# An adaLN block on one core: prologue by halves of the tokens, weights of the second head pair earlier

### Which function is being tuned?

```python
mod = (silu(c) @ wmod).reshape(1, 6, 1, -1)
sa, ca, ga, sb, cb, gb = (mod[:, i] for i in range(6))
ga, gb = sign(ga) * max(|ga|, 0.25), sign(gb) * max(|gb|, 0.25)
h = layernorm(x) * (1 + ca) + sa
h = h * rsqrt(mean(h * h) + 1e-6) * norm_w            # in attention
Q, K, V = (h @ W.T + h @ A.T @ B.T / 16 for W, A, B in q, k, v)
Q, K = rope(Q), rope(K)
out = softmax(Q @ K.T / sqrt(128) + window_mask) @ V
x = x + ga * (h_in + out @ wo.T + out @ oA.T @ oB.T / 16)
x = x + gb * moe(layernorm(x) * (1 + cb) + sb)
```

### Which lines change?

The tokens are loaded in two halves behind the modulation's first columns, and the normalisation runs by halves. Per block of 128 tokens, two instructions of VectorE now make `(x - mean) * (1 + ca)` and `* rstd + sa`, where there were a normalisation of the block (on VectorE for one half, on ScalarE for the other) and a product and a sum per half. The low-rank products of the first pair are made straight from the unsplit float32 matrices. The first four projections stand ahead of the rest of the modulation on TensorE; the folds of the second pair's weights stand after the fourth projection's rotation, and their lo parts move from VectorE to GpSimd, as does the gating of the first output weights. Loads are reordered to match. The diff, cut to its core:

```diff
 FILL_AT_6 = {e: j for j, e in enumerate(e for e in FILL_AT if e[0] != "G")}
 
-AHEAD = ([("G", m) for m in range(3)]
-         + [("Q", 0), ("Q", 1), ("V", 0), ("Q", 2), ("Q", 3), ("V", 1), ("Q", 4), ("Q", 5), ("V", 2),
-            ("Q", 6), ("Q", 7), ("V", 3), ("P", 0), ("G1", 0), ("G1", 1), ("G1", 2)])
+AHEAD = [("G", 0), ("G", 1), ("G", 2), ("Q", 0), ("Q", 1), ("Q", 2), ("Q", 3), ("V", 0), ("P", 0),
+         ("G1", 0), ("G1", 1), ("G1", 2), ("V", 1), ("Q", 4), ("Q", 5), ("V", 2), ("Q", 6), ("Q", 7),
+         ("V", 3)]
...
@@ -283,8 +282,10 @@
 
         @block.sync
         def _(sp):
-            sp.dma_start(x_sb[:, :, :], x.rearrange("(b p) d -> p b d", p=128)).then_inc(ld_x, 16)
             sp.dma_start(wm_sb[:, :, 0:2 * D], w_mod[:, :, 0:2 * D]).then_inc(ld_mod_a, 16)
+            for b in range(0, NB, 4):
+                sp.dma_start(x_sb[:, b:b + 4], x[b * 128:b * 128 + 512].rearrange(
+                    "(b p) d -> p b d", p=128)).then_inc(ld_x[b // 4], 16)
 
             def load_pair(p, slot):
                 sp.dma_start(w_raw[:, slot], w_qkv[bass.ds(p, 1)].rearrange("o p k n -> (o p) k n")) \
@@ -303,21 +304,23 @@
                     .then_inc(v_moved[slot], 16)
                 sp.dma_start(v_off[64:128, slot, :], v_sb[0:64, slot, :]).then_inc(v_moved[slot], 16)
 
+            sp.dma_start(lora_all_raw, lora_all).then_inc(ld_lora_all, 16)
             load_lora(0)
+            load_pair(0, 0)
+            sp.dma_start(id_sb[:, :], ident).then_inc(ld_id, 16)
+            sp.dma_start(nw_sb, norm_w).then_inc(ld_norm, 16)
+            for dst, src in ((cos_sb[:, :], cos_t), (sin_sb[:, :], sin_t)):
+                sp.dma_start(dst, src).then_inc(ld_tab, 16)
+            sp.wait_ge(filled, 3)
+            load_lora(1)
             sp.dma_start(wm_sb[:, :, 3 * D:5 * D], w_mod[:, :, 3 * D:5 * D]).then_inc(ld_mod_b, 16)
-            load_pair(0, 0)
             for at in (2 * D, 5 * D):
                 sp.dma_start(wm_sb[:, :, at:at + D], w_mod[:, :, at:at + D]).then_inc(ld_mod_c, 16)
-            sp.dma_start(id_sb[:, :], ident).then_inc(ld_id, 16)
-            for dst, src in ((nw_sb, norm_w), (tie_sb, tie), (gw_sb, gate_w)):
+            load_pair(1, 1)
+            load_wo(0, 0)
+            load_wo(1, 1)
+            for dst, src in ((tie_sb, tie), (gw_sb, gate_w)):
                 sp.dma_start(dst, src).then_inc(ld_small, 16)
-            for dst, src in ((cos_sb[:, :], cos_t), (sin_sb[:, :], sin_t)):
-                sp.dma_start(dst, src).then_inc(ld_tab, 16)
-            sp.wait_ge(lora_lo, 1)
-            load_lora(1)
-            load_wo(0, 0)
-            load_pair(1, 1)
-            load_wo(1, 1)
...
+            pool.wait_ge(h_normed, NB)
+            for m in range(1, 3):
+                lo_of_weights(pool, m + 1, 0, m)
             pool.wait_ge(all_hi, 1)
             pool.tensor_tensor(out=lora_c[64:96], in0=lora_all_raw[64:96],
                                in1=lora_c[64:96].bitcast(f32), op=ALU.subtract).then_inc(all_lo, 1)
             pool.wait_ge(all_lo, 1)
-            pool.wait_ge(lora_hi, 1)
-            pool.tensor_tensor(out=lora_p[32:64], in0=lora_raw[32:64],
-                               in1=lora_p[32:64].bitcast(f32), op=ALU.subtract).then_inc(lora_lo, 1)
-            pool.wait_ge(lora_lo, 1)
+            lo_of_lora(2)
+            rotate(ahead("Q", 1), 1, 0)
+            rotate(ahead("Q", 3), 3, 0)
             for m in range(3):
-                lo_of_weights(pool, m + 1, 0, m)
+                lo_of_weights(pool, m + 4, 1, m)
+            pool.wait_ge(rotated, 8)
             pool.wait_ge(mod_ready, 3)
             pool.memset(v_off[0:64, :, 0, :], 0.0).then_inc(zeroed, 1)
             pool.wait_ge(zeroed, 2)
-            for n in range(1, 8, 2):
-                rotate(ahead("Q", n), n, 0)
+            rotate(ahead("Q", 5), 5, 0)
+            rotate(ahead("Q", 7), 7, 0)
+            pool.wait_ge(mod_kept, 4)
+            gate_wo(pool, ahead("P", 0), 1, 0)
             lo_of_wo(1, 0)
...
+            lo_of_lora(3)
...
+            squares(0)
+            root(0)
+            hi_of_weights(ahead("G", 0), 0, 0)
+            hi_of_weights(ahead("G", 1), 0, 1)
+            act.wait_ge(ld_norm, 16)
+            hi_of_h(0)
+            hi_of_h(1)
+            squares(1)
+            root(1)
+            hi_of_weights(ahead("G", 2), 0, 2)
+            act.wait_ge(ld_lora_all, 16)
+            act.activation(lora_c[:, :], lora_all_raw, ACT.Copy).then_inc(all_hi, 1)
+            split_lora_hi(1, None)
+            hi_of_h(2)
+            hi_of_h(3)
             act.wait_ge(squared, NB)
-            for kind, n in AHEAD[3:]:
-                if kind == "V":
-                    keep_values(ahead(kind, n), n, 0)
+            keep_values(ahead("V", 0), 0, 0)
             for m in range(3):
                 hi_of_weights(ahead("G1", m), 1, m)
+            for n in range(1, 4):
+                keep_values(ahead("V", n), n, 0)
             hi_of_wo(1, 0)
             split_lora_hi(2, FILLS_AHEAD)
...
+            for half in range(2):
+                dve.wait_ge(ld_x[half], 16)
+                mean_and_variance(x_sb, range(4 * half, 4 * half + 4), 8 * half)
...
+                dve.wait_ge(rows_kept, 2)
+                for b in range(4 * half, 4 * half + 4):
+                    dve.scalar_tensor_tensor(out=res[:, b], in0=x_sb[:, b],
+                                             scalar=mean_var[:, b, 0:1], in1=mod_a[:, 1],
+                                             op0=ALU.subtract, op1=ALU.mult).then_inc(h_scaled, 1)
...
+                for b in range(4 * half, 4 * half + 4):
+                    dve.wait_ge(h_scaled, b + 1)
+                    dve.scalar_tensor_tensor(out=res[:, b], in0=res[:, b], scalar=rstd[:, b:b + 1],
+                                             in1=mod_a[:, 0], op0=ALU.mult, op1=ALU.add) \
+                        .then_inc(h_done, 1)
...
+            invert(slice(0, 4), 1)
+            scale_h(0)
+            shift_h(0)
+            invert(slice(4, NB), 2)
+            scale_h(1)
+            mean_square(0)
+            fold(ahead("G", 0), 16, 0, 0)
+            normalise_h(0)
+            shift_h(1)
+            fold(ahead("G", 1), 16, 0, 1)
+            lo_of_weights(dve, 1, 0, 0)
+            lo_of_h(0)
+            lo_of_h(1)
+            mean_square(1)
+            fold(ahead("G", 2), 16, 0, 2)
+            normalise_h(1)
             dve.wait_ge(ld_tab, 32)
-            for n in range(8):
-                turn(ahead("Q", n), n // 2, n)
+            turn(ahead("Q", 0), 0, 0)
+            lo_of_h(2)
+            turn(ahead("Q", 1), 0, 1)
+            lo_of_h(3)
+            turn(ahead("Q", 2), 1, 2)
+            turn(ahead("Q", 3), 1, 3)
+            dve.wait_ge(mod_ready, 2)
+            dve.tensor_copy(mod_c[:, 0], bank[2][:, 0:KD])
+            dve.tensor_scalar(out=mod_c[:, 1], in0=bank[2][:, KD:2 * KD], scalar1=1.0, scalar2=None,
+                              op0=ALU.add).then_inc(cols_kept, 1)
             fold_wo(ahead("P", 0), 16, 0)
             for m in range(3):
                 fold(ahead("G1", m), 16, 1, m)
-            gate_wo(dve, ahead("P", 0), 1, 0)
-            for m in range(3):
-                lo_of_weights(dve, m + 4, 1, m)
+            turn(ahead("Q", 4), 2, 4)
+            turn(ahead("Q", 5), 2, 5)
+            keep_gates()
+            turn(ahead("Q", 6), 3, 6)
+            turn(ahead("Q", 7), 3, 7)
+            dve.wait_ge(ld_mask, 16)
...
+            pe.wait_ge(ld_lora_all, 16)
+            pe.wait_ge(ld_lora, 16)
+            for m in range(3):
+                of = ahead("G", m)
+                pe.wait_ge(of[1], of[2])
                 for k in range(KD):
-                    last = pe.matmul(bank[3][:, j:j + 1], wm_sb[:, k, col:col + 128],
-                                     sil_c[:, k:k + 1], start=k == 0, stop=k == KD - 1)
-            last.then_inc(mod_ready, 1)
-            pe.wait_ge(all_lo, 1)
-            lora(ahead("G", 0), 1, 0)
-            lora(ahead("G", 1), 1, 1)
-            pe.wait_ge(ld_mod_c, 32)
-            modulation(bank[1][:, 0:D], 2 * D, D)
-            modulation(bank[1][:, D:2 * D], 5 * D, D).then_inc(mod_ready, 1)
-            lora(ahead("G", 2), 1, 2)
+                    at = m * 256 + k * 128
+                    last = pe.matmul(of[0][:, k * 256:k * 256 + 256], lora_all_raw[0:32, at:at + 128],
+                                     lora_raw[0:32, m * 256:m * 256 + 256], start=True, stop=True)
+                last.then_inc(filled, 1)
...
             turn_h(0)
             turn_h(1)
+            pe.wait_ge(w_lo_done, 1)
+            pe.wait_ge(h_lo, 2)
+            project(ahead("Q", 0), 0, 0)
+            project(ahead("Q", 1), 0, 1)
             turn_h(2)
+            turn_h(3)
+            pe.wait_ge(w_lo_done, 2)
+            project(ahead("Q", 2), 0, 2)
+            project(ahead("Q", 3), 0, 3)
+            pe.wait_ge(ld_mod_b, 16)
+            for j in range(2 * KD):
```

(158 more changed lines are left out.)

4 lines of the change are left out of this document (removed).

### What does the profiler show before the change?

One profiled execution on the slowest core, in us unless ns is written; L12 is line 12 of the kernel. 1 busy time (PEld: TensorE's weight loads), 2 busy tenths in 40 slices (PEclk: granted clock), 3 DMA queues, 4 the chain that ended last, 5 costly groups with the idle time before them and its releaser, 6 DMA issues.

```text
span 484.9 us, 10309 instructions
## 1 busy us (share of the span) xinstructions
PE 439.1 (91%) x3809; PEld 385.1 (79%) x3809; DVE 294.7 (61%) x520; ACT 253.6 (52%) x696; POOL 229.3 (47%) x176
## 2 busy tenths in 40 slices
PE   1689599999999999999999999777698999999994
PEld 0468489889888889888888888766587888888884
DVE  4997957567566566666665665524557444554453
ACT  3641556466566466566466455364575545445441
POOL 2326895555555555555554553201244555645641
PEclk9859799999999999999999999978799999999999
DMA  8910510430420510510600300700021432333311
GB/s 240 355 42 1 142 62 1 99 106 1 115 85 0 130 70 0 138 62 0 161 39 0 82 1 2 207 29 5 23 75 52 140 105 85 113 99 96 109 55 43
DMA packets 17161, 38.45 MB, mean 79 GB/s; under 512 B 2353, under 2 KB 8625, under 8 KB 16625
## 3 DMA queue, kind: packets, MB, share of 16 engines
q1 hardware_dynamic: 16880, 37.73, 26.7%
q10 hardware_dynamic: 256, 0.39, 0.3%
HBM read 29.21 MB, written 1.05 MB: 62 GB/s over the span
## 4 chain that ended last, share of the span: by engine, by line
PE 78%; DVE 11%; ACT 5%; issue 2%; DMA 2%; SPq 0%; POOL 0%; DVEq 0%; ACTq 0%; POOLq 0%
PE bank L1050 52%; PE bank L1293 7%; PE bank L1209 6%; PE bank L1184 6%; PE bank L1195 3%; DMA lora_raw<-in_lora_pairs 2%; DVE o_lo L908 2%; PE bank L1221 2%; ACT probs L620 1%; PE bank L1068 1%; PE bank L1278 1%; DVE w_lo L256 1%; DVE rot_b L781 1%; DVE rot_a L783 1%; DVE q_t L813 1%
## 5 line engine op out<-in xcount | busy, mean ns | idle before, releaser
L1050 PE MATMUL bank<-hi_t,w_hi 128*128 128x512 f32 x240 | 98.6, 411 | 8.8 <-DVE w_lo L256 5.7
L1050 PE MATMUL bank<-lo_t,w_hi 128*128 128x512 f32 x240 | 96.2, 401 | 0.0
L1050 PE MATMUL bank<-hi_t,w_lo 128*128 128x512 f32 x240 | 95.2, 397 | 0.0
L462 POOL TENSOR_TENSOR w_lo<-w_raw,w_hi 128x640 fp32r<-128x640 f32 x28 | 44.2, 1580 | 72.6 <-ACT w_hi L599 72.4
L620 ACT ACTIVATE probs<-probs,neg_max 128x128 f32<-128x128 f32 x128 | 49.6, 391 | 38.3 <-DVE neg_max L899 38.3
L1050 PEld LDWEIGHTS bank<-hi_t,w_hi 128*128 128x128 f32 x240 | 46.6, 194 | 18.2 <-issue 10.6
L1050 PEld LDWEIGHTS bank<-hi_t,w_lo 128*128 128x128 f32 x240 | 46.4, 193 | 10.6
L1050 PEld LDWEIGHTS bank<-lo_t,w_hi 128*128 128x128 f32 x240 | 46.7, 194 | 6.7
L550 ACT ACTIVATE v_sb<-bank 128x512 f32<-128x512 f32 x32 | 19.0, 593 | 56.9 <-PE bank L1050 56.9
L634 ACT ACTIVATE o_norm<-bank,row_inv 128x128 f32<-128x128 f32 x128 | 34.8, 381 | 24.8 <-PE bank L1209 24.8
L399 POOL TENSOR_TENSOR q_t<-rot_a 128x512 f32<-128x512 f32 x16 | 20.6, 1287 | 50.5 <-DVE rot_a L783 49.5
(11 more groups left out here) (152 smaller groups left out, 1198.7 us busy)
## 6 DMA issues: line engine op xcount, KB each, us to landing
w_raw<-in_w_up SPq DMA_DIRECT2D x28, 320.0 KB, 3.0
w_raw<-in_w_qkv SPq DMA_DIRECT2D x8, 768.0 KB, 6.0
v_off<-v_sb SPq DMA_DIRECT2D x8, 512.0 KB, 5.9
v_off<-v_sb SPq DMA_DIRECT2D x8, 448.0 KB, 4.0
wo_raw<-in_w_down SPq DMA_DIRECT2D x28, 128.0 KB, 2.1
lora_raw<-in_lora_pairs SPq DMA_DIRECT2D x9, 384.0 KB, 4.5
wo_raw<-in_w_o SPq DMA_DIRECT2D x8, 256.0 KB, 5.9
x_sb<-in_x SPq DMA_DIRECT2D x1, 1024.0 KB, 6.5
```

The lines of the kernel that those rows point to most:

```text
L462: pool.tensor_tensor(out=w_lo[:, s % 2, 0, 0:UPW], in0=raw_up(s), in1=w_hi[:, s % 2, 0, 0:UPW].bitcast(f32), op=ALU.subtract) \
L1050: last = pe.matmul(dst, lhs(a, at), rhs(b, at), start=n == 1, stop=n == 3 * len(contraction), **more)
```

### What were the times without the change?

| | |
|---|---|
| time, median of 3 runs (lowest to highest) | 489.42 us (487.27 to 489.68) |
| the profiled execution's own time | 486.66 us |
| its span in the trace | 484.9 us |
| TensorE (PE) busy | 439.1 us, 91% of the span |
| VectorE (DVE) busy | 294.7 us, 61% |
| ScalarE (ACT) busy | 253.6 us, 52% |
| GpSimd (POOL) busy | 229.3 us, 47% |
| PE, DVE, POOL busy in 0 to 10 us | 0.00, 3.01, 0.52 us |
| PE, DVE, POOL busy in 10 to 20 us | 8.90, 9.14, 4.68 us |
| PE, DVE, POOL busy in 20 to 30 us | 4.08, 9.66, 4.44 us |
| PE, DVE, POOL busy in 50 to 60 us | 4.29, 9.52, 8.09 us |
| PE, DVE, POOL busy in 60 to 70 us | 10.00, 6.55, 9.92 us |
| granted clock of TensorE, 20 to 30, 40 to 50, 50 to 60 us | 0.67, 1.00, 0.72 |

### What happened to the run time?

About level: a run takes 0.47% less time than it did.

The changed kernel takes 485.6 us (median of 20 runs, 482.55 to 487.78), the kernel before 488.02 us (20 runs beside them, 485.3 to 489.68). The ratio is 0.9953 with a 95% interval of 0.993 to 0.9976: 0.47% faster, some 2.4 us, a third of the 7.3 us forecast (which started from 489.42 us, a median of three runs). The time lies inside the range given, 477 to 487.5 us, and the gain in the case "within 0.5%", which had a chance of 0.13.

What follows compares the result with a forecast made beforehand. The prediction took TensorE to bound the kernel once the steps run, so the gain was its steady stream's earlier start: -2.5 - 5.7 - 1.6 + 2.5 = -7.3 us, giving 482 us, range 477 to 487.5.

Steps and rivals of the forecast that it cites:

- within 0.5%: Whole kernel: the outcome that the time changes by no more than 0.5% either way, given a chance of 0.13.
- An earlier start of the projections: Prologue on TensorE: the first projection was to start near 23 us instead of 30.1, 7 us earlier.
- Scores near 47.5 us: End of the prologue on TensorE: net of returned work, scores were to start near 47.5 us instead of 50.1, minus 2.5 us.
- 4 to 5 were counted: TensorE behind the first projections: gate columns' matmuls, column products and second half's transposes were to return 4 to 5 us.
- The wait of 5.7 us for VectorE's lo parts: Before the first step: TensorE's wait for the second pair's weights was to go, their lo parts now on GpSimd: minus 5.7 us.
- The 1.6 us of slow matmuls behind the wait: Behind that wait: eight matmuls 0.43 us apart at the low clock, 0.23 later; their cost was to go, minus 1.6 us.
- GpSimd's lag gives back 2.5 us: First step: VectorE's third set was to wait for GpSimd's rotation, as GpSimd arrives hardly earlier; 2.5 us given back.

### Why the forecast of 482 us was wrong

The main cause: the change brings TensorE into the first step 6.9 us earlier, and 5.0 of these are lost within that step, by the second of its two groups of tokens, because the new order of work on the other engines is not early with it. First comes ScalarE: it keeps strict order, the first softmax stands behind the split of pair 0's output weights, and that waits for a gating which the change had moved to GpSimd, behind a rotation. The exponentials start 5.8 us after the maximum they need (51.72 to 57.55 us). In the kernel before, ScalarE stood ready and waited 3.98 us for that maximum, so the first exponential is only 1.9 us ahead of the old one (57.55 against 59.43 us): the lead that then reaches the last step. TensorE waits 3.4 us, and Q and the attention output behind these waits run partly at the low clock (granted 0.66 from 60 to 70 us). With the gating alone moved ahead of the rotation, the exponentials came 5.1 us earlier and the lead that reached the last step rose from 2.0 to 4.5 us. That is the shown cause of half of the loss; the other half is held by the two limits behind it, pair 2's weights on VectorE and GpSimd's rotation (last point below).

Of the Trainium skill, the page "PSUM — Partial Sum Buffer", section "Engine vs sequencer instructions", states that the queues of ScalarE, VectorE and GpSimd are strictly first in, first out. The trace agrees: ScalarE stood 4.86 us before the split of the output weights, until 54.54 us, though the maximum for its softmax was ready from 52.41 us on.

Point by point:

- An earlier start of the projections, near 23 us instead of 30.1: held, 23.8 us. The reason given was not exact: before the change the first half was turned at 24.64 us, ahead of the second half's last normalisation (25.41 to 28.45 us), and the projections stood behind the transposes of both halves (28.51 us).
- Scores near 47.5 us, 2.5 earlier: mis-sized, 48.98 us, 1.1 earlier. From the first projection to the scores TensorE took 25.2 us, against 20.0 before: 5.2 us more, where 4 to 5 were counted, and the start was 0.8 us late. The first twelve matmuls took 5.46 us, all at the low clock, against 4.77 before.
- The wait of 5.7 us for VectorE's lo parts goes: held. GpSimd ended them at 44.3 us (forecast near 45), and the fill follows the scores directly.
- The 1.6 us of slow matmuls behind the wait go: only moved, so nothing of it is counted as won here. The first fill runs at full speed, but the waits at 57 to 61 us bring the low clock back for the fills and products behind them.
- GpSimd's lag gives back 2.5 us, by VectorE's third set waiting for a rotation: this is the step that failed. 5.0 us came back, and not by that wait, which the changed kernel does not have. I followed GpSimd's new load to VectorE and did not follow it to ScalarE, whose order had the split of the gated weights ahead of the first exponential. The forecast wait did appear, 0.65 us long with the gating moved ahead and 2.94 us with pair 2's weights requested earlier as well (482.25 us). With the residual updates left out on top, it was gone, and the lead of 9.7 us at the second group (1.1 us of it from a clock that rose earlier in that execution's prologue) was kept whole to the last step (479.84 us). Leaving the same updates out of the changed kernel alone saved nothing (486.35 us against 486.41 before the change).

The sum, read at the row maxima of the scores that VectorE makes in every step: 6.9 us won at the first (1.1 by earlier scores and 5.7 by the wait), 5.0 lost by the second group, 1.9 to 2.0 us carried to the last step, and 2.4 us in the medians. The three limits hide one another, so none of them is worth its wait: VectorE's 7.5 us wait for weights was worth nothing alone (486.27 us, ratio 0.997 to the kernel before).

Left open: how much of a lead reaches the end. From the first row maximum of the last step to the end, the six profiled executions with the change, alone or edited further, took 176.7 to 177.0 us, the one of the kernel before 174.6; 40 to 50 us behind that maximum TensorE's granted clock was 0.73 to 0.84 in the six and 1.00 in the one. In the medians the largest lead, 9.7 us, became 6.6 us, and the changed kernel without the residual updates, 3.1 us ahead at the last step, gained 0.1 us. With one traced execution of each kernel it is not shown whether the change brings this about or the executions merely differ; the changed kernel's runs lie between 482.55 and 487.78 us, a spread larger than its lead. Nor was the gating tried together with the residual updates left out but the late load kept, which would price the two limits behind ScalarE apart.

### What carries over to other kernels?

Work that is moved to an idle engine must be followed to every engine that waits for it, in that engine's order: the moved gating was small (1.3 us), but it stood ahead of a softmax. A lead won in a prologue is worth only what the first steady step lets through, so list for that step when each engine arrives, and take the latest. A long wait in the trace is not a price: the 7.5 us wait here hid behind another, and only removing it showed that.

### What was not expected of the hardware?

- Waits of 2.52 and 0.88 us on a TensorE that had been busy for 19.9 of the 20 us from 30 to 50, at the full clock, were followed by a granted clock of 0.66 from 60 to 70 us. The projection behind took 2.76 us (62.12 to 64.88) where six such matmuls took 1.55 us at the full clock (55.17 to 56.72). A single wait of 2.75 us, in the kernel with the gating moved and the weights requested earlier, was followed by a granted clock of 0.83 from 70 to 80 us.
- VectorE's product of two on-chip float32 operands (the last of the gates) took 0.69 us in the kernel before, with GpSimd idle, and 1.66 us in the changed kernel (46.59), with GpSimd's rotation running beside it. The lo part of 128x512 weights took 0.68 us alone on VectorE in the changed kernel, and three of them 5.27 us in the kernel before, where GpSimd worked for most of that time. Of the Trainium skill, "GPSIMD Engine Reference", section "1. Specifications", states that GpSimd's interfaces to on-chip memory are shared with VectorE and contend with VectorE instructions that have two inputs there; these rows agree.

The last product of the gates in the kernel before, then in the changed kernel with GpSimd's rotation beside it:

```profile
35.34 0.69 DVE L857 SCALAR_TENSOR_TENSOR mod_b<-v_sb,mod_b 128x512 f32<-128x512 f32 x1
```

```profile
46.23 1.46 POOL L404 TENSOR_TENSOR q_t<-rot_b 128x512 f32<-128x512 f32 x1
...
46.59 1.66 DVE L842 SCALAR_TENSOR_TENSOR mod_b<-v_sb,mod_b 128x512 f32<-128x512 f32 x1
```
